# First MoE in parts of 12 and 20 columns, with a rearranged front and its eighth shared tile in the first retention step

### What is the reference?

```python
def moe(h):                                   # h: 4096 tokens x 256, layer-normalised
    probs = softmax(h @ router_w + router_bias)            # 16 experts, the 16th is the identity
    top_w, top_i = top_k(probs, 2)
    combine = sum(one_hot(top_i) * (top_w / (sum(top_w) + 1e-6)))
    routed = combine[:, 15:16] * h
    for e in range(15):
        routed += combine[:, e:e+1] * (silu(h @ gate_w[e]) * (h @ up_w[e]) @ down_w[e])
    gate = conv1d(h, conv_w, taps=3, causal)
    return silu(gate) * (h @ shared_up_w) @ shared_down_w + routed

x = x + 0.5 * moe(layernorm(x))               # first MoE
x = x + retention_2_layers(layernorm(x))      # 16 heads of 16, FFN of 1024, batch 4 x 1024 tokens
x = x + 0.5 * moe(layernorm(x))               # second MoE, the same weights
```

### What was edited?

`PLAN_A` makes the first MoE's parts 12 and 20 columns (tiles 0 to 2 and 3 to 7), with three batches of routing (tiles 0-2, 3-6, 7) instead of two; the number of pairs stays 46, with 19 of them in the first part instead of 23. Columns 12 to 31 instead of 16 to 31 are combined in the tail. In the front the order of the stages is changed: the first batch's logits are taken before tile 3 is evacuated, tile 3 is routed after the first batch is turned, ScalarE and VectorE split the weights before they work on the second batch. 12 blocks of the first table that only the second MoE needs are cleared from pair 19 on instead of ahead of the loop. In the tail the gate and up products of shared tile 7 move from the opening into the first retention step, with a copy of the shared weights of their own (two loads) and a result bank of their own (`acc_ps`), and the steps between the tail's parts are redistributed; tile 7 is stored in one transfer instead of four; queries and keys of the first tile are scaled in two steps with a part of the tail between them.

```diff
--- before.py
+++ after.py
@@ -60,9 +60,10 @@
 
 
 SINGLE = tuple(range(t, t + 1) for t in range(NT))
-PLAN_A = plan_of((16, 16), 4, 8, (range(0, 4), range(4, 8)), SINGLE, SINGLE[0:4] + (range(4, 6), range(6, 8)))
+PLAN_A = plan_of((12, 20), 4, 8, (range(0, 3), range(3, 7), range(7, 8)), SINGLE, SINGLE[0:4] + (range(4, 6), range(6, 8)))
 PLAN_B = plan_of((16, 16), 3, 6, (range(0, 4), range(4, 8)), (range(0, 4),) + tuple(range(t, t + 1) for t in range(4, 8)),
                  (range(0, 4), range(4, 6), range(6, 8)))
+LATE_COL = PLAN_A.parts[0]
 ROWS = [max(plan.nblks[b] + plan.parts[b] for plan in (PLAN_A, PLAN_B)) for b in range(HALVES)]
 
 NL = 2
...
@@ -400,23 +402,29 @@
                     last = pe.transpose(target[:, k, s * P:(s + 1) * P], normal(t * SUB + s)[:, k * P:(k + 1) * P], ident[:, :])
             return last
 
+        def gate_up(t):
+            return acc_ps if begins and t == NT - 1 else (gu_ps, t_ps)[t % 2]
+
+        def shared_in_weights(t):
+            return w_in_last if begins and t == NT - 1 else w_sh
+
         def gate_products(pe, t):
             for c in range(TAPS):
                 for k in range(KD):
                     w = slice((c * KD + k) * P, (c * KD + k + 1) * P)
-                    pe.matmul((gu_ps, t_ps)[t % 2][:, 0, :], w_sh[:, w], columns(t)[:, k, c:c + TILE], start=c == 0 and k == 0,
+                    pe.matmul(gate_up(t)[:, 0, :], shared_in_weights(t)[:, w], columns(t)[:, k, c:c + TILE], start=c == 0 and k == 0,
                               stop=c == TAPS - 1 and k == KD - 1)
 
         def up_products(pe, t):
             for k in range(KD):
-                last = pe.matmul((gu_ps, t_ps)[t % 2][:, 1, :], w_sh[:, up_at + k * P:up_at + (k + 1) * P], columns(t)[:, k, HALO:],
+                last = pe.matmul(gate_up(t)[:, 1, :], shared_in_weights(t)[:, up_at + k * P:up_at + (k + 1) * P], columns(t)[:, k, HALO:],
                                  start=k == 0, stop=k == KD - 1)
             return last
 
         def down_products(pe, t):
             for s in range(SUB):
-                last = pe.matmul(shared_ps[:, s, :], hidden(t)[:, s * P:(s + 1) * P], w_sh[:, down_at:down_at + D],
-                                 start=True, stop=True)
+                w = w_down_last[:, :] if begins and t == NT - 1 else w_sh[:, down_at:down_at + D]
+                last = pe.matmul(shared_ps[:, s, :], hidden(t)[:, s * P:(s + 1) * P], w, start=True, stop=True)
             return last
 
         def sync(sp):
@@ -443,6 +451,8 @@
 
             sizes = [NBLKS[b] + PARTS[b] for b in range(HALVES)]
             chunks = [(b, b, r, min(CLEAR, sizes[b] - r)) for b in range(HALVES) for r in range(0, sizes[b], CLEAR)]
+
+            chunks += [(0, b, r, min(CLEAR, ROWS[b] - r)) for b in range(HALVES) for r in range(sizes[b], ROWS[b], CLEAR)]
 
             def clear(chunk):
                 of, b, r, n = chunk
@@ -472,7 +482,7 @@
             if begins:
                 sp.wait_ge(zeros_set, 1)
                 for chunk in chunks:
-                    if chunk[0] == 0:
+                    if chunk[0] == 0 and chunk[2] < sizes[0]:
                         clear(chunk)
                 for n in range(PIECES):
                     load_piece(n)
@@ -517,6 +527,9 @@
                     load_block(q + XB)
                 if q >= LAG:
                     store_y(q - LAG)
+                for chunk in chunks:
+                    if begins and q == PAIR0[1] and chunk[0] == 0 and chunk[2] >= sizes[0]:
+                        clear(chunk)
                 if begins and KEEP <= q < KEEP + PIECES:
                     n = q - KEEP
                     sp.dma_start(low_dram[:, piece(n)], w_lo[:, piece(n)].bitcast(F32)).then_inc(low_kept, 16)
...
@@ -674,11 +687,11 @@
                 evacuate(1)
                 root(3)
                 evacuate(2)
+                take_logits(0)
                 evacuate(3)
-                root(4)
-                take_logits(0)
                 warm(ACT.Exp)
                 exponent(0)
+                root(4)
                 normalise(4)
                 normalise(5)
                 evacuate(4)
@@ -697,13 +710,12 @@
                 shared_gate(2)
                 evacuate(6)
                 evacuate(7)
-                for n in range(7, 13):
+                take_logits(1)
+                take_logits(2)
+                for n in range(7, PIECES):
                     high_weights(n)
                 shared_gate(3)
-                take_logits(1)
                 warm(ACT.Exp)
-                for n in range(13, PIECES):
-                    high_weights(n)
                 exponent(1)
                 warm(ACT.Silu)
             else:
@@ -1053,11 +1065,11 @@
                 normalise(3)
                 tables()
                 statistics(4)
+                soften(0)
                 statistics(5)
-                invert(4)
-                soften(0)
                 share(0)
                 run(choose(0, 0))
+                invert(4)
                 run(choose(0, 1))
                 mark(0)
                 run(plan(0))
@@ -1071,22 +1083,23 @@
                     low_weights(n)
                 run(place_blocks(0))
                 shared_product(1)
-                for n in range(4, 7):
+                for n in range(4, 6):
                     low_weights(n)
                 add_shared(0)
+                low_weights(6)
                 shared_product(2)
-                for n in range(7, 13):
+                for n in range(7, 10):
+                    low_weights(n)
+                add_shared(1)
+                for n in range(10, PIECES):
                     low_weights(n)
                 shared_product(3)
                 soften(1)
-                add_shared(1)
                 share(1)
                 run(choose(1, 0))
                 add_shared(2)
                 run(choose(1, 1))
                 mark(1)
-                for n in range(13, PIECES):
-                    low_weights(n)
                 add_shared(3)
                 later = rest()
             else:
@@ -1150,8 +1163,8 @@
                     combine(c)
 
             if begins:
-                finish(range(combined, LATE_FROM * SUB))
-                dve.tensor_copy(wk_late[:, :, :], wk[:, :, LATE_FROM * SUB:])
+                finish(range(combined, LATE_COL))
+                dve.tensor_copy(wk_late[:, :, :], wk[:, :, LATE_COL:])
                 dve.wait_ge(placed, HALVES)
...
@@ -1331,10 +1346,10 @@
                 turn(2)
                 route(0)
                 route(1)
+                route(2)
                 turn(3)
-                route(2)
+                turn_logits(0)
                 route(3)
-                turn_logits(0)
                 shared_in(0)
                 turn(4)
                 turn(5)
@@ -1345,12 +1360,13 @@
                 shared_down(0)
                 shared_in(2)
                 turn(6)
+                shared_down(1)
+                route(6)
                 turn(7)
+                route(7)
                 shared_in(3)
-                route(6)
-                route(7)
-                shared_down(1)
                 turn_logits(1)
+                turn_logits(2)
                 shared_down(2)
                 shared_down(3)
             else:
...
@@ -1427,15 +1445,13 @@
                 if n == 1:
                     for dst, const in consts:
                         sp.dma_start(dst, const).then_inc(consts_in, 16)
-            for t in range(STORED_EARLY, NT - 1):
+            sp.dma_start(w_in_last[:, :], weights[:, 0:down_at]).then_inc(held["last_in"], 16)
+            sp.dma_start(w_down_last[:, :], weights[:, down_at:SHARED_COLS]).then_inc(held["last_in"], 16)
+            for t in range(STORED_EARLY, NT):
+                sp.wait_ge(late.x_done, (t + 1) * SUB - FROM)
                 if t >= LATE_FROM:
-                    sp.wait_ge(late.x_done, (t + 1) * SUB - FROM)
                     sp.wait_ge(late.shared_added, t + 1 - LATE_FROM)
                 sp.dma_start(tile_view(out, t), x_sb[:, t * SUB:(t + 1) * SUB, :]).then_inc(x_stored, 16)
-            sp.wait_ge(late.shared_added, NT - LATE_FROM)
-            for c in range(COLS - SUB, COLS):
-                sp.wait_ge(late.x_done, c + 1 - FROM)
-                sp.dma_start(out[c * P:(c + 1) * P, :], x_sb[:, c, :]).then_inc(x_stored, 16)
             sp.wait_ge(late.s_gu_done, NT - LATE_FROM)
 
         def tail_scalar(act):
...
@@ -1494,23 +1511,23 @@
 
             for i in range(2):
                 pool.wait_ge(y_stored[i], 16 * len(range(i, NPAIRS, 2)))
-            for c in range(FROM, COLS - 2):
+            for c in range(FROM, SPARE_FROM):
                 pick(c)
-            pool.wait_ge(late.s_acc_done, NT - LATE_FROM)
+            pool.wait_ge(late.s_acc_done, NT - 1 - LATE_FROM)
             yield
-            for c in range(COLS - 2, COLS):
+            for c in range(SPARE_FROM, COLS):
                 pick(c)
 
```

(124 more changed lines are left out.)

9 lines of the change are left out of this document (5 added, 4 removed).

### What did one profiled run look like?

One profiled execution on the slowest core, in us unless ns is written; L12 is line 12 of the kernel. 1 busy time (PEld: TensorE's weight loads), 2 busy tenths in 40 slices (PEclk: granted clock), 3 DMA queues, 4 the chain that ended last, 5 costly groups with the idle time before them and its releaser, 6 DMA issues.

```text
span 1586.0 us, 30701 instructions
## 1 busy us (share of the span) xinstructions
PE 1352.2 (85%) x11824; PEld 1107.3 (70%) x11824; DVE 1009.4 (64%) x2391; ACT 611.4 (39%) x1032; POOL 572.1 (36%) x460
## 2 busy tenths in 40 slices
PE   6872968886899999999998999999999776497886
PEld 3361967645788788878886887888887535396853
DVE  5651435558877877777768778887787544254623
ACT  5620534431343424343443334333445253263520
POOL 0626033152422332224324433454353613404342
PEclk9986989998999999999999999999999888698998
DMA  9963559661000000000010000000002463355543
GB/s 326 368 212 123 161 170 295 210 204 35 21 2 2 1 2 1 2 1 31 8 55 5 1 1 15 15 15 9 7 28 88 156 225 134 115 174 169 182 139 99
DMA packets 113628, 150.98 MB, mean 95 GB/s; under 512 B 12241, under 2 KB 96081, under 8 KB 113489
## 3 DMA queue, kind: packets, MB, share of 16 engines
q1 hardware_dynamic: 99088, 113.36, 21.5%
q0 software_dynamic: 12288, 33.57, 6.5%
q10 hardware_dynamic: 2112, 2.10, 0.4%
HBM read 77.56 MB, written 71.43 MB: 94 GB/s over the span
## 4 chain that ended last, share of the span: by engine, by line
PE 54%; DVE 14%; another core or an unknown queue 6%; issue 4%; ACT 2%; POOL 0%; DVEq 0%; ACTq 0%; POOLq 0%
PE l_w_ps L83 8%; PE l_w_ps L85 7%; PE l_w_ps L84 7%; DVE l_probs L2191 4%; PE l_banks L2468 3%; PE l_rm_ps L2500 3%; PE l_banks L83 2%; PE l_banks L84 2%; PE l_banks L85 2%; PE l_rm_ps L2493 2%; DVE l_f_lo L2222 2%; PE b_gu_ps L83 2%; PE b_gu_ps L85 1%; DVE l_full L2153 1%
## 5 line engine op out<-in xcount | busy, mean ns | idle before, releaser
L2191 DVE TENSOR_TENSOR l_probs<-l_banks,l_past 128x512 f32<-128x512 f32 x256 | 159.9, 681 | 32.2 <-PE l_banks L2468 32.1
L1945 ACT ACTIVATE l_act_f<-l_w_ps,l_ffn_b 128x512 f32<-128x512 f32 x120 | 82.6, 689 | 170.7 <-PE l_w_ps L85 165.6
L83 PE MATMUL l_w_ps<-l_w_hi,l_f_hi 128*128 128x256 f32 x496 | 143.7, 290 | 2.6 <-DVE l_f_lo L2222 2.4
L84 PE MATMUL l_w_ps<-l_w_lo,l_f_hi 128*128 128x256 f32 x496 | 139.6, 282 | 0.0
L85 PE MATMUL l_w_ps<-l_w_hi,l_f_lo 128*128 128x256 f32 x496 | 139.5, 281 | 0.0
L2038 POOL TENSOR_TENSOR l_g_lo<-l_q,l_g_hi 128x1024 fp32r<-128x1024 f32 x16 | 38.2, 2388 | 262.0 <-ACT l_g_hi L1936 262.0
L805 POOL DMA_INDIRECT b_picked<-rows,b_pos_i x64 | 61.1, 954 | 135.3 <-DMA rows<-b_yb 87.3
L83 PE MATMUL l_w_ps<-l_b_hi,l_w_hi 128*128 128x512 f32 x240 | 102.4, 427 | 0.3 <-ACT l_f_hi L1946 0.3
L83 PEld LDWEIGHTS l_w_ps<-l_w_hi,l_f_hi 128*128 128x128 f32 x496 | 93.3, 188 | 8.7 <-issue 8.7
L2025 POOL TENSOR_TENSOR l_q_wide<-l_q,l_pair_mask 128x1024 f32<-128x1024 f32 x32 | 60.0, 1896 | 108.9 <-DVE l_q L2169 108.9
L2222 DVE TENSOR_TENSOR l_f_lo<-l_act_f,l_f_hi 128x512 fp32r<-128x512 f32 x128 | 85.8, 702 | 18.5 <-ACT l_f_hi L1946 18.4
(11 more groups left out here) (424 smaller groups left out, 4049.5 us busy)
## 6 DMA issues: line engine op xcount, KB each, us to landing
rows<-a_zeros SPq DMA_DIRECT2D x14, 1024.0 KB, 10.7
a_xb<-rows SPq DMA_DIRECT2D x46, 256.0 KB
rows<-a_yb SPq DMA_DIRECT2D x46, 256.0 KB
b_xb<-rows SPq DMA_DIRECT2D x46, 256.0 KB
rows<-b_yb SPq DMA_DIRECT2D x46, 256.0 KB
a_w_in<-in_moe_w SPq DMA_DIRECT2D x15, 384.0 KB, 10.0
low_dram<-a_w_lo SPq DMA_DIRECT2D x15, 384.0 KB
b_w_lo<-low_dram SPq DMA_DIRECT2D x15, 384.0 KB
```

What stands on the lines that cost most here:

```text
L83: tensor.matmul(out, w_hi, x_hi, start=start, stop=False)
L84: tensor.matmul(out, w_hi, x_lo, start=False, stop=False)
L1945: nc.scalar.activation(act_f[:, f, :], hidden_ps(b, f), ACT.Gelu, bias=ffn1_b[:, b.layer, f:f + 1]).then_inc(act_done, 1)
L2191: dve.tensor_tensor(probs[c % 2][:, r * w:(r + 1) * w].rearrange("p (h n) -> p h n", n=P), banks[:, r, :].rearrange("p (h n) -> p h n", n= ...
```

### What were the times without the change?

| | |
|---|---|
| median of 3 runs | 1590.21 us (1587.51 to 1590.91) |
| profiled execution | 1587.86 us, span 1586.0 us |
| mean granted TensorE clock | 0.933 |
| busy: PE, DVE, ACT, POOL | 1352.2, 1009.4, 611.4, 572.1 us |
| DMA | 150.98 MB, mean 95 GB/s |

### What was expected?

Bounds: the first MoE's scatters, which delay and starve the expert loop, and the retention opening (TensorE full) and first step (VectorE full). Sum 3 + 7 - 4 + 4 = 10 us faster: 1580 us, between 1569 and 1594.

### Did it help?

New time over old: 1.0091, so slower.

| | median | against the kernel before |
|---|---|---|
| before | 1587.5 us (10 runs, 1582.75 to 1592.03) | |
| after | 1602.8 us (10 runs, 1596.58 to 1606.05) | 1.0091 (1.0074 to 1.0108) |

The profiled execution after took 1597.7 us, 9.9 us more than the one before (1587.9 us); it lies in the lower part of its runs, so the trace shows some 10 of the 14 us.

A forecast was written before the change was run, and what follows sets the result against it.

The forecast's parts named there:

- The front gains 3 us: First MoE: expert loop starts about 14 us earlier, second scatter begins 14 us earlier and ends some 3 us earlier.
- The second scatter starves the loop: First MoE: during the second 32 scatters, near 112 to 155 us, TensorE is busy 7.7 of 40 us.
- The eighth shared tile leaves a full TensorE for one with room, 7 us: Retention opening to first step: moving the tile's products, 5.4 + 1.9 us, off a full TensorE gains 7 us.
- Four columns cost 4 us of VectorE: Tail: four more columns to combine cost 4 x 2 x 0.47 = 4 us of a full VectorE.
- The way down and 8 gathers fewer in the loop, 4 us: Tile's way down, and 8 gathers leaving the expert loop: perhaps 4 us more gained, an estimate.
- The strongest way to a slower time, 1600 us: Unsplit weights make second scatter end 11 us later; full VectorE passes on some 6 us; slower overall: chance 0.15.

### Why was the prediction wrong?

The prediction said 1580 us, 10 us faster; the kernel went to 1602.8 us, 14 us slower. The main cause is that the change moved four columns' gathers and additions out of the first MoE's expert loop, where taking them out gave nothing that can be measured, into the retention opening and its first step. Without these gathers and additions, and with all else of the change, the kernel took 1590.1 us (ratio to before 1.0014, 0.9996 to 1.0032), against 1602.8 with them. About half of their cost is one wait: the opening's first burst of gathers grew from 16 to 22, and ScalarE, which needs a result of TensorE, got it only some 3 to 4 us after the burst's last gather had begun. With a single pause of GpSimd put in after 16 gathers the time fell to 1596.3 us, 6.5 us less. Another 5.7 us lie between the kernel with that pause (ratio to before 1.0050) and the one without the four columns (1.0014). They are the columns' remaining cost, known to some 4 us either way; up to 3 us of it may be burst again, an estimate from the two kernels' waits, since the kernel without them has 14 gathers in it; where in the tail the rest lies was not separated. The last 2 us (1.0014) can't be told from zero.

Point by point:

- **The front gains 3 us.** The prediction let the first scatter shrink by 8 transfers and begin 3 us earlier, the loop start 14 us earlier, and the second scatter, 8 transfers longer, end 3 us earlier. The start of the first scatter was right (45.2 to 41.3 us). The last of its transfers began 12.3 us earlier (75.5 against 87.8), near the 14 of the sum, but the loop began only 7 us earlier. The rows landed 6.3 us after that transfer's start in place of 2.7, at 81.8 us, with the DMA engines' busy share at 0.95 from 76 to 81 us; and TensorE had eight down products of the shared expert to do first, until 86.7 us, which had waited for an addition that VectorE ended at 83.1. The weights, which the prediction named as what could take the earlier start away, were split by 74.4 us. The second scatter began 9.0 us earlier, lasted 10.2 us longer and so ended 1.2 us later (154.8 against 153.6). The idea that this scatter's end, and not the loop's start, sets the loop's end held: the pair of blocks that follows it came at 162.9 us before and 164.4 after, and the loop ended 2.5 us later. The front's gain was nothing that can be measured, and not 3 us: the sum had the right shape, and the second scatter's start was 5 us off.
- **The second scatter starves the loop.** Right in what it does, and under-used. The prediction took the starved stretch as a fixed price for 40 transfers. It is a price for issuing these without a pause: with four pauses of about 2 us in the second scatter the changed kernel took 1582.7 us, 20 us less, though the scatter ended 7 us later.
- **The eighth shared tile leaves a full TensorE for one with room, 7 us, with another few for its way down.** This step failed. In a kernel with the tail's part of the change alone, and the first MoE as before, it made no difference (ratio 1.0001, 0.9987 to 1.0015): the opening became 12.4 us shorter and the first retention step 13.4 us longer. In the chain of waits of the changed kernel, the moved tile's 7.1 us of gate and up products stand whole in the first step (379.57 to 386.64):

```profile
379.57 5.35 PE a_acc_ps L415 x12
384.92 1.72 PE a_acc_ps L420 x4
386.64 0.22 PE l_rm_ps L2522 x2
...
388.02 2.48 DVE l_probs L2230 x4
```

  The prediction had read TensorE's busy share in that step, 17.7 of 30 us, as room. The share doesn't say so: in this step TensorE and VectorE take turns, each waiting for the other's last result, and seven microseconds put between two turns, in TensorE's order, delay the next masking of scores by as much. The step's other 6 us were not separated.
- **Four columns cost 4 us of VectorE.** Mis-sized, and the largest miss. They were priced by their own additions (8 of 0.47 us). They also brought 8 gathers of GpSimd at 1.25 us each, a term that the sum didn't have. In the order of the tail six gathers more stand in the first burst, and ScalarE's wait ahead of the gate of shared tile 5 grew from 11.1 to 19.0 us. That cost 6.5 us by the run with one pause, and 5.7 us more go with the columns, 12 us in all for a term of 4.
- **The way down and 8 gathers fewer in the loop, 4 us.** Nothing that the runs show: the loop's end did not move earlier, and with the whole front changed and the four columns left out the time stayed that of the kernel before (1.0014).
- **The strongest way to a slower time, 1600 us,** came close in its number, with a scatter 11 us later and a full VectorE as its reasons. The scatter ended 1.2 us later, and the run without the four columns shows that the front is not what cost.

The profile that was read ahead of the prediction had the missing row. From 308.78 to 329.1 us GpSimd gathers without a pause, and ScalarE idles 11.11 us, up to 331.33, for something that the profile doesn't name, though TensorE's products in front of it end at 324.5. The kernel before paid this too: with a pause after 8 gathers it took 1583.6 us (ratio 0.9967, 0.9951 to 0.9983).

The trace shows 10 of the 14 us, as its execution is at the lower end of its runs; the other 4 us weren't located.

### What carries over to other kernels?

Look in the profile for an engine that waits for something unnamed while GpSimd issues a long run of indirect transfers. If one is there, price the run by its length and not only by its bytes, count how many transfers an edit adds to it, and try a wait of GpSimd for the other engines' progress after every few transfers: here this gave 5, 6.5 and 20 us in three places. Where no such wait shows, these runs give no reason for a pause. Work that costs nothing in a loop gains nothing by leaving it, and can cost where it lands. Moving products from a full TensorE to a stretch where it is 60% busy gives nothing where that stretch is a chain of turns; look for what the next turn waits for, not for the busy share.

### What did the runs show of the hardware?

In some bursts of GpSimd's indirect transfers (one every 1.25 us in most, 1.27 to 1.29 us on average) TensorE's signals reach the other engines late. In the opening the gate of shared tile 5 needs TensorE's products and waits for them:

| kernel | first burst | its last gather begins | products end | gate begins |
|---|---|---|---|---|
| the tail's part of the change alone | 14 | 327.42 | 327.83 | 330.72 |
| changed, without the four columns | 14 | 327.12 | 326.28 | 329.59 |
| before | 16 | 328.14 | 324.45 | 331.33 |
| changed, with a pause after 16 gathers | 16 | 327.95 | 324.33 | 331.45 |
| changed | 22 | 337.83 | 327.49 | 342.15 |

The gate comes 2.5 to 4.3 us after the last gather begins, though the products end up to 10 us before it or just after it. In the second scatter it is the same: in its 50 us the changed kernel's loop turned three pairs of blocks (at 106.7, 110.3 and 124.4 us), and one wait of ScalarE for something unseen lasted 26.9 us, as the waits from 100 to 165 us show:

```profile
ACT a_bg L663 <- remote: 32.4, 2, 26.9
```

It is not so in every burst. In the kernel before, the first scatter has 32 transfers from 45.2 to 87.8 us, with the DMA engines' share at 1.0 from 40 to 80 us, and ScalarE takes TensorE's products that end at 71.84 us at 71.88. With a pause after 8 gathers in the kernel before, 20 gathers follow from 324.56 to 352.3 us without a pause, and inside them TensorE's products that end at 333.32 are taken at 333.35. What sets the one kind of burst apart from the other stays open. That the DMA engines are full in one without the delay, and only a quarter busy from 140 to 160 us in one with it, speaks against their bandwidth.

The delay is that of the signal, as far as the trace's own times of the semaphores' updates show. In the changed kernel four groups of matmuls that end at 327.49, 328.36, 329.24 and 332.68 us by their rows update their semaphores at 342.13, 342.22, 342.31 and 342.41, that is 0.09 us apart. The last group's eight products alone are some 1.9 us of work and the two groups of transposes 0.87 us each, so nearly all of it was done before the first of these updates came. In the kernel before, from 450 to 900 us, where there is no such burst, TensorE's updates follow the rows' ends by 0.01 to 0.12 us. ScalarE's and VectorE's updates follow within 0.01 us in the late bursts too. Why TensorE's are held no run tells.

The Trainium skill, SBUF — State Buffer, section "Who interferes with whom", has it that "DMA never contends with a compute engine", and its trap of VectorE blocking GpSimd's descriptors works the other way round: there GpSimd is the one that is held. Here GpSimd kept its pace, and TensorE's signal was 14.6 us late; taken as saying that transfers cost the engines beside them nothing, the sentence does not hold in this case, and the measurement decides. A matmul's end in the profile is modelled, as the Trainium skill, Perfetto Trace Analysis, section "Summary: the profiler window per engine type", also has it for TensorE (an estimated end); the times of the updates are what tells the two apart here.
